# Inputs in thirds of a pair through a ring of seven, and the attention's product one step behind its scores

**Trace summary.** How to read it: one execution, slowest core, us unless ns; L and a number is a source line. 1 busy time by engine, 2 the same in 40 slices (tenths; PEclk the granted TensorE clock), 3 DMA queues, 4 the chain that set the end, 5 groups by cost and what they waited for, 6 DMA issues and landing times.

```text
span 581.8 us, 9604 instructions; the slowest of 8 cores (561.7 to 581.8 us)
## 1 busy us (share of the span) xinstructions
PE 447.3 (77%) x3846; PEld 274.0 (47%) x3846; DVE 207.9 (36%) x504; ACT 132.4 (23%) x361; POOL 93.6 (16%) x169
## 2 busy tenths in 40 slices
PE   1441999939779699788689989797998977587543
PEld 0120678816435355344346545454654446455442
DVE  0001021013682223456232355732335464326642
ACT  0001110101113333121136411132741211432100
POOL 0000000001201112331110240410125040116101
PEclk9856899969789899797879989797999885688855
DMA  8799999999979999979978996989889600000010
GB/s 259 183 319 342 336 335 338 263 335 310 321 262 322 344 303 336 346 212 333 316 284 297 338 332 233 340 280 325 302 280 341 239 8 15 2 0 1 15 21 7
DMA packets 32838, 142.19 MB, mean 244 GB/s; under 512 B 16006, under 2 KB 19241, under 8 KB 23977
## 3 DMA queue, kind: packets, MB, share of 16 engines
q1 hardware_dynamic: 32794, 141.58, 74.0%
HBM read 140.39 MB, written 1.18 MB: 243 GB/s over the span
## 4 chain that ended last, share of the span: by engine, by line
PE 44%; DMA 18%; DVE 15%; SPq 11%; POOL 6%; issue 3%; ACT 2%; POOLq 0%; DVEq 0%; ACTq 0%
PE PS L366 38%; DMA xt<-in_x 15%; SPq L325 6%; POOL region L867 5%; PE PS L369 5%; SPq L310 3%; DVE probs L1330 2%; DMA i_scratch<-region 2%; DVE region L1117 1%; SPq L282 1%; ACT region L737 1%; DVE region L1226 1%; DVE region L1123 1%; PE PS L582 1%; DVE region L1214 1%
## 5 line engine op out<-in xcount | busy, mean ns | idle before, releaser
L366 PE MATMUL PS<-w_kv,xt 128*64 128x384 f32 x768 | 164.1, 554 | 63.9 <-DMA xt<-in_x 63.9
L366 PEld LDWEIGHTS PS<-w_kv,xt 128*64 128x64 f32 x768 | 51.7, 150 | 122.7 <-DMA xt<-in_x 65.7
L366 PE MATMUL PS<-region 64*64 64x64 f32 (+6 forms) x1256 | 89.9, 296 | 13.0 <-DVE region L1250 9.1
L366 PEld LDWEIGHTS PS<-region 64*64 64x64 f32 (+4 forms) x1256 | 79.9, 170 | 19.8 <-issue 17.4
L837 ACT ACTIVATE probs<-PS,nmax 32x64 f32<-32x64 f32 x64 | 19.5, 305 | 202.1 <-DVE nmax L1324 201.2
L1314 DVE TENSOR_TENSOR pair_kT<-PS,qk_bias 96x256 f32<-96x256 f32 x32 | 13.5, 421 | 134.1 <-PE PS L366 133.8
L864 POOL TENSOR_TENSOR region<-region,powers 128x1 f32<-128x1 f32 (+1 forms) x32 | 6.3, 197 | 264.1 <-DVE region L1117 115.5
L867 POOL TENSOR_TENSOR region<-region,powers 128x1 f32<-128x1 f32 (+1 forms) x36 | 47.5, 1319 | 4.6 <-DVE region L1186 2.1
L952 POOL COPY x_own<-xt 128x48 f32<-128x48 f32 x64 | 14.3, 276 | 205.0 <-DMA xt<-in_x 146.3
L366 PE MATMUL PS<-w_q,xt 128*32 128x192 f32 x768 | 46.0, 344 | 0.0
L366 PE MATMUL PS<-cw,region 128*128 128x512 f32 (+3 forms) x96 | 37.8, 524 | 0.0
(11 more groups left out here) (154 smaller groups left out, 513.1 us busy)
## 6 DMA issues: line engine op xcount, KB each, us to landing
w_kv<-in_Wkv SPq DMA_DIRECT2D x32, 2304.0 KB, 12.4
w_q<-in_Wq SPq DMA_DIRECT2D x32, 1152.0 KB, 14.4
xt<-in_x SPq DMA_DIRECT2D x32, 384.0 KB, 11.7
region<-in_w SPq DMA_DIRECT2D x3, 2304.0 KB, 40.1
cw<-in_kqvT SPq DMA_DIRECT2D x1, 1152.0 KB
region<-in_w0T SPq DMA_DIRECT2D x1, 579.0 KB, 18.3
region<-in_w SPq DMA_DIRECT2D x1, 576.0 KB, 41.3
cw<-in_kqvT SPq DMA_DIRECT2D x1, 576.0 KB
```

The source lines that it names most:

```text
L366: return nc.tensor.matmul(dst, lhsT, rhs, start=first, stop=last)
```

**Old kernel.**

- time, median of 3 runs: 586.05 us (581.88 to 586.5)
- the profiled execution: 581.88 us, its span 581.8 us (slowest of 8 cores, 561.7 to 581.8)
- TensorE (PE) busy: 447.3 us (77%), weight loads (PEld) 274.0 us
- VectorE / ScalarE / GpSimd busy: 207.9 (36%) / 132.4 (23%) / 93.6 us (16%)
- main DMA queue (q1): 141.58 MB, 74.0% of 16 engines' span
- each w_kv / w_q / xt load: 2304 / 1152 / 384 KB, 12.4 / 14.4 / 11.7 us from issue to landing
- chain that ended last: PE 44%, DMA 18%, DVE 15%, SyncE's queue 11%, POOL 6%

**Task.**

```python
# tok: x is 64 images, flat is [64 images, 64 patches, 768]
q = einsum('bnf,nfd->bnd', flat, Wq) + bq        # Wq, Wk, Wv: [64, 768, 192], one matrix a patch
k = einsum('bnf,nfd->bnd', flat, Wk) + bk
v = einsum('bnf,nfd->bnd', flat, Wv) + bv
scores = einsum('bnd,cnd->nbc', q, k) / sqrt(192)
attn = einsum('nbc,cnd->bnd', softmax(scores), v)
att = layer_norm(attn) * ln_g + ln_b + flat @ p1_w + p1_b
h = att @ w0 + b0; h = h @ w1 + b1; h = h @ w2 + b2; h = h @ w3 + b3; h = h @ w4 + b4
h = softmax(h + att @ p2_w + p2_b)
# attn layer, on x = layer_norm(h), 12 heads of 64: k, v, q each = ln(xn @ W.T + 0.1 * gelu(xn @ m1.T + b) @ m2.T + b)
def step(M, kvq):
    out_t = M @ q_t;  kn = k_t / (|k_t| + 1e-6);  pred = M @ kn
    return M - (pred + lr * (pred - v_t)) kn^T, out_t
h = h + sigmoid(x @ Wg.T + bg) * (outs @ Wo.T)
# ffn, on x = layer_norm(h)
h = h + layer_norm((relu(x @ W1.T + b1) @ W2.T + b2) @ Wo.T + bo)
```

**Modification.** A third of a pair is two of the six 128-row blocks of its inputs, with the k, v and q weights for them in one array (2304 columns) and the patches in a tile of two blocks. Third n goes into buffer n % 7; it is loaded when TensorE and GpSimd are done with third n - 7. TensorE waits for each third at its first use. The own queries' matmuls follow their third, the first two of them before the last k and v matmuls. The transpose of the probabilities and the product with v come one step later than before; k and v therefore have three buffers instead of two, and the probabilities' transpose goes to bank 2, where k and q are turned. The copy of the own patches (x_own) has two buffers and is made by thirds. All chunks but the last run three points later (`LAG`); the last but one runs its first 32 rounds without three idle ones (`DENSE`) and the rest by a new `BESIDE_LAST`. The last chunk uses banks 0, 1 and 2 in its early rounds, does its product with the patches at round 0, and waits for the chunk before it (vs_ready, w_ready) only at round 13. Other engines use `bank_of` in the same way, which is not shown.

```diff
+THIRDS = 3
+RING = 7
+LAG = 3
+KV_COLS, THIRD_COLS = 8 * ATT, 12 * ATT
...
-AT_SCORES, AT_PT, AT_ATTN = 0, 64, 192
+AT_SCORES, AT_PT, AT_ATTN = 0, 384, 192
...
+
+        LAST_BANKS = {"attn": 1, "proj": 2, "xT": 0, "mod": 2, "gate": 1}
+        MORE_BANKS = {"attn": 4, "proj": 5, "xT": 4, "mod": 5, "gate": 4}
+
+        def bank_of(j, stage):
+
+            return (LAST_BANKS if j == CHUNKS - 1 else MORE_BANKS)[stage]
...
-        w_kv = [sb(f"w_kv{i}", [P, 2, 2, CH, ATT]) for i in range(2)]
-        w_q = [sb(f"w_q{i}", [P, 2, CH, ATT]) for i in range(2)]
-        xt = [sb(f"xt{i}", [P, CH, P]) for i in range(2)]
-        x_own = sb("x_own", [P, CH, P])
-        kv = [sb(f"kv{i}", [P, 2 * ATT]) for i in range(2)]
+        w_in = [sb(f"w_in{i}", [P, THIRD_COLS]) for i in range(RING)]
+        xt = [sb(f"xt{i}", [P, 2, P]) for i in range(RING)]
+        x_own = [sb(f"x_own{i}", [P, CH, P]) for i in range(2)]
+        kv = [sb(f"kv{i}", [P, 2 * ATT]) for i in range(3)]
...
-            n = POINTS * (step - CPAIRS) + point
-            both = [(j, n - ROUNDS * j) for j in range(CHUNKS) if 0 <= n - ROUNDS * j < LENGTH]
-            both = [(j, BESIDE_LAST.get(r, LENGTH) if j == CHUNKS - 2 and r >= 35 else r) for j, r in both]
+            both = []
+            for j in range(CHUNKS):
+                at = POINTS * (step - CPAIRS) + point - ROUNDS * j
+                r = at if j == CHUNKS - 1 else at - LAG
+                if j == CHUNKS - 2:
+                    r = BESIDE_LAST.get(at, LENGTH) if step >= PAIRS else DENSE[r] if r >= 0 else r
+                if 0 <= r < LENGTH:
+                    both.append((j, r))
...
-        BESIDE_LAST = {35: 39, 36: 40, 39: 41, 41: 42, 44: 43, 47: 44, 49: 58, 52: 45, 53: 46, 59: 47, 60: 48, 61: 49, 62: 50, 65: 51, 68: 52}
+        BESIDE_LAST = {35: 32, 36: 33, 37: 34, 40: 39, 41: 40, 43: 41, 45: 42, 47: 43, 49: 44, 51: 58, 53: 45, 54: 46, 59: 47, 60: 48,
+                       61: 49, 62: 50, 65: 51, 68: 52}
+        DENSE = [r for r in range(32) if r not in (11, 20, 22)]
...
-            def load_kv(t):
-
-                if t >= 2:
-                    sp.wait_ge(S["kv_mm"], t - 1)
+            def load(n):
+
+                if n >= RING:
+                    sp.wait_ge(S["third_mm"], n - RING + 1)
+                    sp.wait_ge(S["own_copied"], n - RING + 1)
                     settled(sp)
-                sp.dma_start(w_kv[t % 2][:, :, :, :, :], d["Wkv"][t]).then_inc(S[f"kv_in{t % 2}"], 16)
-
-            def load_rest(t):
-
-                if t >= 2:
-                    sp.wait_ge(S["own_q_mm"], t - 1)
-                    sp.wait_ge(S["own_copied"], t - 1)
-                    settled(sp)
-                sp.dma_start(xt[t % 2][:, :, :], d["x"][t]).then_inc(S[f"x_in{t % 2}"], 16)
-                sp.dma_start(w_q[t % 2][:, :, :, :], d["Wq"][t]).then_inc(S[f"q_in{t % 2}"], 16)
-
-            def load_pair(t):
-                load_kv(t)
-                load_rest(t)
-
-            load_pair(0)
+                t, u = divmod(n, THIRDS)
+                sp.dma_start(xt[n % RING][:, :, :], d["x"][t, u]).then_inc(S[f"in{n % RING}"], 16)
+                sp.dma_start(w_in[n % RING][:, :], d["W"][t, u]).then_inc(S[f"in{n % RING}"], 16)
+
+            for n in range(3):
+                load(n)
             small = [(cst[:, :], d["consts"]), (qk_bias[:, :, :, :], d["bqk"]), (vecs[:, 0:9], d["vecs"]), (vecs[0:R2, 9:11], d["vecs2"]),
...
+            def between(t, point):
+                for j, r in in_flight(t, point):
+                    chunk(j, r)
+
+            for t in range(STEPS):
+                nexts = [n for n in range(THIRDS * t + RING, THIRDS * (t + 1) + RING) if 15 <= n < THIRDS * PAIRS]
+                between(t, 0)
+                between(t, 1)
+                for n in nexts[0:2]:
+                    load(n)
+                between(t, 2)
+                for n in nexts[2:3]:
+                    load(n)
+                between(t, 3)
...
+                n = THIRDS * t + k // 2
+                if k % 2 == 0:
+                    pe.wait_ge(S[f"in{n % RING}"], (n // RING + 1) * 32)
                 for e in range(2):
-                    last = mm(PS[64 * e:64 * e + 64, 0, 0:2 * ATT], xt[t % 2][:, k, 64 * e:64 * e + 64],
-                              w_kv[t % 2][:, e, :, k, :], k == 0, k == CH - 1)
+                    at = (k % 2 * 2 + e) * 2 * ATT
+                    last = mm(PS[64 * e:64 * e + 64, 0, 0:2 * ATT], xt[n % RING][:, k % 2, 64 * e:64 * e + 64],
+                              w_in[n % RING][:, at:at + 2 * ATT], k == 0, k == CH - 1)
...
+            def own_queries(t, u):
+
+                n = THIRDS * t + u
+                if u == 0:
                     need(pe, "q_copied", t)
                 for e in range(2):
                     for o in range(2):
                         rows = slice(T32 * (2 * e + o), T32 * (2 * e + o + 1))
-                        last = mm(PS[rows, 1, 0:ATT], xt[t % 2][:, k + o, 64 * e:64 * e + T32],
-                                  w_q[t % 2][:, e, k + o, :], k == 0, k == CH - 2)
-                if k == CH - 2:
-                    last.then_inc(S["own_q_mm"], 1)
+                        at = KV_COLS + (o * 2 + e) * ATT
+                        last = mm(PS[rows, 1, 0:ATT], xt[n % RING][:, o, 64 * e:64 * e + T32],
+                                  w_in[n % RING][:, at:at + ATT], u == 0, u == THIRDS - 1)
+                last.then_inc(S["third_mm"], 1)
...

                 pe.wait_ge(S["kv_copied"], a + 1)
                 pe.wait_ge(S["q_copied"], a + 1)
                 need(pe, "qkT_ready", 2 * a)
+                need(pe, "pt_copied", a - 1)
                 for k in range(2):
-                    turn(PS[0:HALF, 2, k * P:(k + 1) * P], kv[a % 2][:, k * HALF:(k + 1) * HALF])
+                    turn(PS[0:HALF, 2, k * P:(k + 1) * P], kv[a % 3][:, k * HALF:(k + 1) * HALF])
                 for k in range(2):
                     last = mm(PS[0:HALF, 2, AT_QT + 2 * T32 * k:AT_QT + 2 * T32 * (k + 1)], q[:, k * HALF:(k + 1) * HALF], join_parts)
...
                 need(pe, "exp_ready", 2 * a)
-
-                need(pe, "attnT_ready", a // CPAIRS)
+                need(pe, "attnT_ready", (a - 1) // CPAIRS)
                 for e in range(2):
                     mine = slice(T32 * e, T32 * e + T32)
...
                 need(pe, "pt_copied", a)
-                turn(PS[:, 3, AT_PT:AT_PT + 2 * T32], probs[:, :], 2 * T32).then_inc(S["pt_mm"], 1)
+                pe.wait_ge(S["qkT_ready"], 2 * min(a + 2, PAIRS))
+                turn(PS[:, 2, AT_PT:AT_PT + 2 * T32], probs[:, :], 2 * T32).then_inc(S["pt_mm"], 1)
...
-                if r == 2:
-
-                    need(pe, "vs_ready", j)
-                    need(pe, "w_ready", 2 * j - 2)
-                    pe.wait_ge(S["own_copied"], CPAIRS * (j + 1))
+                if r == (2 if j < CHUNKS - 1 else 0):
+
+                    if j < CHUNKS - 1:
+                        need(pe, "vs_ready", j)
+                        need(pe, "w_ready", 2 * j - 2)
+                    pe.wait_ge(S["own_copied"], THIRDS * CPAIRS * (j + 1))
...
                     pe.wait_ge(S["gate_ready"], j + 1)
+                    if j == CHUNKS - 1:
+                        pe.wait_ge(S["vs_ready"], j)
+                        pe.wait_ge(S["w_ready"], 2 * j - 2)
...
-                a = t - 1
+                a, b = t - 1, t - 2
                 if t < PAIRS:
-                    pe.wait_ge(S[f"x_in{t % 2}"], (t // 2 + 1) * 16)
-                    pe.wait_ge(S[f"kv_in{t % 2}"], (t // 2 + 1) * 16)
                     need(pe, "kv_copied", t)
                     kv_chunk(t, 0)
                     kv_chunk(t, 1)
@@ -707,21 +731,26 @@
                 if t < PAIRS:
                     kv_chunk(t, 2)
                     kv_chunk(t, 3)
+                if 0 <= b < PAIRS - 1:
+                    turn_probs(b)
                 if 0 <= a < PAIRS:
                     scores(a)
                 between(t, 1)
                 if t < PAIRS:
+                    own_queries(t, 0)
+                    own_queries(t, 1)
+                if t < PAIRS:
                     kv_chunk(t, 4)
                     kv_chunk(t, 5)
-                    own_queries(t, 0)
+                if 0 <= b < PAIRS - 1:
+                    attend(b)
+                if t == PAIRS:
+                    turn_probs(PAIRS - 1)
+                between(t, 2)
+                if t < PAIRS:
                     own_queries(t, 2)
-                if 0 <= a < PAIRS:
-                    turn_probs(a)
-                if t < PAIRS:
-                    own_queries(t, 4)
-                between(t, 2)
-                if 0 <= a < PAIRS:
-                    attend(a)
+                if t == PAIRS:
+                    attend(PAIRS - 1)
                 between(t, 3)

...
+            def copy_probs(a):
+
+                act.wait_ge(S["pt_mm"], a + 1)
+                need(act, "attn_mm", a)
```

(73 more changed lines are left out.)

49 lines of the change are left out of this document (20 added, 29 removed).

**Effect.** The kernel now needs 2.1% more time.

The kernel after took 599.17 us (median of 4 runs, 594.87 to 600.01), the kernel before 584.7 us in the same comparison (581.88 to 586.5). The ratio is 1.0209, with a 95% interval of 1.0121 to 1.0298: slower by 2%, where 568 us were forecast.

A forecast was written before the change was run, and what follows sets the result against it. The prediction took transfers to bound the weight stream until 465 us. From 586 us it subtracted 15 us for the stream and 3 us for the end, giving 568 us, between 553 and 583.

The forecast's parts named there:

- the transfers bound the stream: Weight stream until 465 us: transfers limit it, queue share 1.01 at 321 GB/s early, 0.93 and 0.86 near the end.
- one wait of SyncE for a scratch transfer would no longer drain the queue: Stream: freeing thirds singly and holding seven should keep loads queued through one late free or wait; part of the 15 us.
- 15 of 28 us for the stream: Stream: a little over half the possible gain counted, as the start burst, scratch stores, SyncE's waits and busy TensorE remain.
- The 28 us: Stream: most it could gain, if 141.58 MB moved at 324 GB/s throughout, 437 us instead of 465.
- the 465 us: The time until which the forecast took the kernel before to stream weights.
- the probabilities come a step later: Attention in the stream: their transpose moves behind other matmuls, against 24.5 us of TensorE's waits for them.
- 3 us from the end: The 117 us after the stream: gain from the last chunk's free banks and its patches product two rounds earlier.
- the three rounds carried into it: After the stream: the chunk before the last carries three rounds more there, so the 9.1 us wait and neighbours shrink little.
- The way given to the other side: Later chunk work delays attention and last chunk; stream still ends at 465 us, tail grows 7, 593 us; slower chance 0.08.

**Why the prediction was wrong.**

The main cause of the slower time is four waits of SyncE in the stream, for the stores of the chunks' small matrices to DRAM scratch, with no load issued between a store and its wait any more: with these waits removed the kernel took 584.75 us where the kernel after took 599.17, and the same removal in the kernel before gained nothing (584.62 us). (In both, the reads behind the waits fetched as many bytes of an input, so these kernels serve to measure only.) The second cause, less than half as large, lies at the end, where the last but one chunk's rounds run one to five points later, into the last chunk's chain: with the old places for these rounds alone the kernel took 590.94 us, and the stretch behind the stream's last matmul fell from 109.2 to 100.6 us. With both undone it took 575.46 us, 1.6% under the kernel before, and 2.1% under it where that lacks the waits too. By the diff the first cause comes with the move of the chunks by three points, which no run undid by itself; the second comes with the new table of the late rounds, as the kernel with the old places kept the three points.

- The forecast held that the transfers bound the stream. Right until 240 us: from 60 to 240 us the rate was 328 GB/s after and 325 before, the means of the cores, at a share of 1.00 on each core after and 0.97 or 0.98 before. But that is also why little could be won there. From 240 us on it is only half the story: with the waits for the stores one point later the rate was that of before, 305 GB/s, and the time still 599.12 us.
- It held that one wait of SyncE for a scratch transfer would no longer drain the queue, as seven thirds are held. This step failed. The store landed behind the loads that stood in the queue, and its landing ended the wait; as nothing was issued behind the store, the queue was empty by then. Before, the loads ahead of such a store had almost all moved when it was issued (33 GB/s from 250 to 253 us, around the first), and the next load stood behind it. SyncE's waits for four stores grew from 13.0 to 67.6 us on the slowest core, nothing was issued for 17.5 and 21.0 us, and the rate fell to 99 GB/s in the 6 us in which the first store landed. A ring of six thirds in place of seven changed the time by nothing that can be measured (596.45 us). Buffers only help while their loads can be issued.
- It counted 15 of 28 us for the stream, as the scratch stores still queue behind loads. The term had the right thing in it and the wrong size and sign. The stream's last matmul came 4.7 us later, the mean of the cores, not 15 us earlier. Without the waits, and with the old order at the end, it came 5.3 us earlier. The 28 us were too large from the start: they counted the first 60 us as open to gain, where the rate went from 274 to 264 GB/s. And the 465 us were the end of the loads; on the core they were read from, the stream's last matmul starts at 476.6 us.
- It held that the probabilities come a step later, so that TensorE waits less for them. Right: 24.5 us of TensorE's waits behind VectorE's probabilities went. In exchange, TensorE waited 22.0 us behind VectorE, which waited for the matrices to be read back (14.9 us in the mean of the cores), and its waits for inputs rose from 26.8 to 30.9 us in the mean.
- It took 3 us from the end. Wrong: the end grew from 102.2 to 109.2 us. The forecast named the three rounds carried into it, and only took them as a smaller gain; it did not ask where the update and the state of the last but one chunk would stand in the last chunk's chain. With the old places of these rounds the end took 100.6 us, so what is left of the change there is worth 1.6 us at most; no run took the last chunk's own banks or its earlier product away.
- The way given to the other side was near: the stream ends as late as before and the end grows by 7 us, 593 us. The end grew by just that; what it lacked was a stream that ends later, through SyncE's queue.

What stays open is how the 14.4 us of the waits divide between the gap in the loads and the late read-back. Each costs without the other. With the loads put behind the wait the kernel before took 592.29 us (a ratio of 1.0114, 1.0003 to 1.0225), though VectorE waited less for the reads (5.7 us, 14.7 before, the means of the cores). With two thirds issued behind the store and the read a point later, the kernel after took 599.12 us though the transfers' rate was that of before: VectorE's waits for the reads had grown (28.5 us, 24.7 after), and TensorE waited 22.9 us behind it (16.2 after). With one third issued behind each store it took 592.87 us, within a wide interval (1.0031 to 1.0236). So feeding the queue at the price of a later read won nothing. Open is also what puts so many more loads ahead of the stores, which landed 3.4 and 10.2 us after issue before and 15.3 and 19.6 us after (medians of the two kinds): with the loads behind the wait in the kernel before, SyncE's waits for its stores rose from 13.9 to 26.1 us, not to 65.3 (means of the cores), so the order is not all of it, and the ring of six changed nothing.

**What to carry to other kernels.**

When one engine issues both the bulk loads and a small store that it must wait for, look at what stands in the queue ahead of the store and what is issued between the store and the wait, as one buffer more or less made no difference here, and at who waits for the data to come back. A shift of a whole schedule by a few points moves such pairs against the loads too, and a new place for the late rounds can put them into the chain that ends the kernel; check each of these places on its own, as here a gain of 1.6% by the rest of the change was hidden by two losses of 2.5% and 1.0%.

**What was not expected of the hardware.**

- With the scratch transfers on ScalarE's queue and the loads on SyncE's, 96 KB took 20.3 us to land in scratch for one of the two matrices and 6.9 us for the other, whose read back took 28.7 us (medians of two each); at the end of the kernel before, with no loads about, a store and its read took 2.54 and 2.34 us (the chain of core 4). A separate queue did not spare them the loads each time.
- The first 60 us moved less in kernels with thirds: 255 to 265 GB/s in seven of them, 272 in the one with the scratch transfers on ScalarE's queue, and 274 to 278 in those with pairs, the means of the cores. Between the means of the two groups, 262 and 276 GB/s, that is 0.8 MB, or under 3 us at 325 GB/s. Thirds are smaller loads and more packets (46,618 in all, 32,794 before), but no run takes the start apart, so the reason is not shown.
